# First mixture rebuilt: biases inside W1, halves read straight from PSUM, norm and gate per 1024 tokens

**Profiler page.** The page is one execution under the profiler, slowest core; times in us unless marked ns, Lnnn a source line. Parts: engine busy times, 40 slices in busy tenths (PEclk is TensorE's granted clock), DMA queues, the critical chain, the costliest instruction groups (busy, mean ns, idle before and its releaser), DMA issues. The chain is left out here.

```text
span 2049.1 us, 36683 instructions
## 1 busy us (share of the span) xinstructions
PE 1706.3 (83%) x12706; PEld 803.0 (39%) x12706; DVE 1599.0 (78%) x2938; ACT 918.1 (45%) x1258; POOL 590.7 (29%) x626
## 2 busy tenths in 40 slices
PE   5669999999993788888888567777886399999998
PEld 3423333323331465556555551222221144444443
DVE  6536877777776799999998468999997477777775
ACT  3546665666662776777777250001010323333331
POOL 3420000000000255555555410000002155555555
PEclk9879999999996999999999668999999599999999
DMA  7663454444533000000000160322210200000000
GB/s 259 249 149 93 120 138 121 130 121 120 130 82 103 1 1 0 0 0 0 0 0 1 68 261 33 129 79 80 74 74 12 68 6 10 10 10 10 10 10 16
DMA packets 88431, 142.56 MB, mean 70 GB/s; under 512 B 31728, under 2 KB 54896, under 8 KB 86928
## 3 DMA queue, kind: packets, MB, share of 16 engines
q1 hardware_dynamic: 87760, 140.79, 22.6%
q10 hardware_dynamic: 576, 0.53, 0.1%
HBM read 106.67 MB, written 34.60 MB: 69 GB/s over the span
## 5 line engine op out<-in xcount | busy, mean ns | idle before, releaser
L1461 PE MATMUL ps<-arena 128*128 128x128 f16 (+1 forms) x4608 | 565.8, 276 | 0.0
L1681 POOL TENSOR_TENSOR arena<-arena 128x512 f32<-128x512 f32 (+2 forms) x384 | 372.6, 970 | 319.0 <-DVE arena L1649 298.9
L1461 PEld LDWEIGHTS ps<-arena 128*128 128x128 f16 x4608 | 351.1, 100 | 240.5 <-issue 8.9
L1503 ACT ACTIVATE arena<-ps,arena 128x512 f32<-128x512 f32 x320 | 219.3, 685 | 271.4 <-PE ps L1428 190.2
L1235 DVE SCALAR_TENSOR_TENSOR arena<-arena,masks 128x1024 f32<-128x1024 f32 x256 | 320.5, 1327 | 6.3 <-PEq L1187 5.4
L648 ACT ACTIVATE arena<-ps 128x1024 f32<-128x1024 f32 x256 | 249.0, 1026 | 148.1 <-PE ps L574 148.1
L1204 PE MATMUL ps<-arena 128*32 128x512 f32 x2048 | 245.0, 623 | 70.8 <-DVE arena L1235 70.8
L1428 PE MATMUL ps<-arena 128*128 128x512 f16 x960 | 269.9, 392 | 38.7 <-ACT arena L1503 20.6
L1630 DVE TENSOR_TENSOR arena<-arena 128x512 f16<-128x512 f32 x320 | 241.8, 758 | 60.0 <-ACT arena L1508 57.0
L667 DVE TENSOR_SCALAR arena<-arena 128x1024 f32<-128x1024 f32 x256 | 170.5, 677 | 106.4 <-ACT arena L648 105.5
L1508 ACT CAST arena<-arena 128x512 f16<-128x512 f32 x320 | 197.8, 618 | 10.4
(11 more groups left out here) (156 smaller groups left out, 1802.3 us busy)
## 6 DMA issues: line engine op xcount, KB each, us to landing
arena<-rec_rows SPq DMA_DIRECT2D x256, 128.0 KB, 2.7
arena<-qk_parts SPq DMA_DIRECT2D x64, 256.0 KB, 4.0
arena<-gat_rows SPq DMA_DIRECT2D x8, 2048.0 KB, 7.2
qk_parts<-arena SPq DMA_DIRECT2D x8, 1024.0 KB, 4.4
gat_values<-arena SPq DMA_DIRECT2D x16, 512.0 KB, 2.8
arena<-gat_values SPq DMA_DIRECT2D x16, 512.0 KB, 8.5
x_res<-x SPq DMA_DIRECT2D x8, 512.0 KB, 7.4
arena<-adj SPq DMA_DIRECT2D x8, 512.0 KB, 8.8
```

The source lines that it names most:

```text
L1461: last = nc.tensor.matmul(k.bank2(bank)[:, at_col:at_col + n], h[:, u, hp, j, i * P:(i + 1) * P], w2[:, wp, j, piece * n:(piece + 1) * n], ...
L1503: nc.scalar.activation(h32[:, j % 2, :], k.ps[:, 4 + j % 2, :], (ACT.Relu, ACT.Gelu)[ex.layer], bias=b1[:, j:j + 1], scale=1.0 / WS).then_ ...
L1681: tt(y, y, prod[:, i % 2, width:2 * width], ALU.add).then_inc(sum_step, 1)
```

**Old kernel.**

| | us |
|---|---|
| median of 3 runs | 2047.88 |
| lowest, highest | 2047.31, 2056.36 |
| the profiled execution's own time | 2051.03 |
| its span | 2049.1 |
| busy in it: TensorE matmul, VectorE, ScalarE, POOL | 1706.3, 1599.0, 918.1, 590.7 |
| busy from 880 to 920 us, in the first mixture (40 us): TensorE, VectorE, ScalarE, POOL | 35.70, 36.81, 30.23, 22.82 |

**Task.**

```python
def _layernorm(x, axis=-1, eps=1e-05):
    m = jnp.mean(x, axis=axis, keepdims=True)
    v = jnp.var(x, axis=axis, keepdims=True)
    return (x - m) / jnp.sqrt(v + eps)
...
        gate_logits = x_flat @ Wg + bg + bias
        topk_vals, topk_idx = jax.lax.top_k(gate_logits, TOP_K)
        topk_w = jax.nn.softmax(topk_vals, axis=-1)
        combine = (jax.nn.one_hot(topk_idx, NUM_EXPERTS, dtype=x.dtype) * topk_w[..., None]).sum(axis=1)
        h = jax.nn.relu(jnp.einsum('td,edh->teh', x_flat, W1) + b1)
        y = jnp.einsum('teh,ehd->ted', h, W2) + b2
        out = jnp.einsum('ted,te->td', y, combine)
```

**Change tried.** The first mixture gets a function of its own, `experts0`; the second keeps `experts`. ScalarE's norm now gives `(x - mean) * rs + 1`, so that the 128 features of each token add up to 128, and the biases b1 and bg are folded into the weights: each row of W1 gets b1/128 less the column's mean added, which f32 matmuls with ones and two passes of VectorE do once. The hidden chunks are in three PSUM banks; ScalarE writes the high half straight from PSUM in f16, and VectorE makes the low half from the same bank. Statistics and gate are done for 8 tiles at a time, every second unit. b2 is added by one f32 matmul of the turned gate weights with a block-diagonal b2 for 4 tiles, which VectorE adds to x. The products have three buffers in place of two, and the loops are written out in place of a loop with registers.

```diff
-def weights0(k):
-    t = k.t
-    return ExpertWeights(k, 0, E * 256, t["L0_ffn_W1p"], t["L0_ffn_b1T"], t["L0_ffn_Wg"], [t["L0_ffn_bg"], t["L0_ffn_bias"]],
-                         t["L0_ffn_W2"], t["L0_ffn_b2"])
+class Experts0Weights:
+
+    HIDDEN = E * 256
+
+    def __init__(self, k):
+        t = k.t
+        self.arena = a = Arena(k)
+        self.K = self.HIDDEN // P
+        self.w1 = a.take([self.HIDDEN])
+        self.b1 = a.take([self.HIDDEN])
+        self.w2 = a.take([self.K, D])
+        self.wg = a.take([E])
+        self.bg = a.take([2, E])
+        self.b2 = t["L0_ffn_b2"]
+        row = lambda v, n: v.rearrange("(o e) -> o e", o=1).to_broadcast([P, n])
+        self.loads = [(self.w1, t["L0_ffn_W1p"]), (self.b1, row(t["L0_ffn_b1r"], self.HIDDEN)), (self.wg, t["L0_ffn_Wg"]),
+                      (self.bg[:, 0, :], row(t["L0_ffn_bg"], E)), (self.bg[:, 1, :], row(t["L0_ffn_bias"], E)),
+                      (self.w2, t["L0_ffn_W2"].rearrange("e (j p) d -> p (e j) d", p=P))]
...
+    T, G = 4, 8
+    TOK = T * P
+    UNITS, GROUPS = B * C // T, B * C // G
+    STEPS = 16
+    PRODS = 3
+    WS1, WS2, WSG = 8.0, 64.0, 64.0
+    PASSES = ((0, 0), (0, 1), (1, 0))
...
+    w1 = a.take([2, HIDDEN], F16)
+    w2 = a.take([2, K, D], F16)
+    wg = a.take([2, E], F16)
+    ones = a.take([P])
+    b2_blocks = a.take([G * D])
+    key = a.take([E])
+    stats = a.take([G, 6])
+    tmp = a.take([3, G])
+    mean, ve, rs, offset = a.take([G]), a.take([G]), a.take([G]), a.take([G])
+    xn = a.take([G, D])
+    xT = a.take([4, 2, TOK], F16)
+    h = a.take([2, 2, K, TOK], F16)
+    prod = a.take([PRODS, E * D])
+    l = a.take([G, E])
+    at = a.take([G, E])
+    hot = a.take([2, G, E])
+    top = a.take([2, G])
+    pick = a.take([G])
+    q = a.take([2, G])
+    w = a.take([2, G, E])
+    wT = a.take([P])
...
+    H_BANKS = (4, 5, 6)
+    AUX_BANK = 7
+    TURN_AT, LOGITS_AT, GATE_FROM, EXP_AT, TURN_W_AT, BIAS_AT = (8, 10), 1, 2, 7, 11, (13, 15)
...
+    def norm_batch(n):
+
+        return n // 2 + 1 if n % 2 == 0 and n // 2 + 1 < GROUPS else None
+
+    def gate_group(n):
+
+        return (n + 1) // 2 if n % 2 and (n + 1) // 2 < GROUPS else None
...
+            def sum_columns():
+                pe.wait_ge(consts_made, E + 1)
+                for i in range(4):
+                    last = nc.tensor.matmul(k.ps[:, i, :], ones, ex.w1[:, i * 512:(i + 1) * 512], start=True, stop=True)
+                last = nc.tensor.matmul(k.ps[:, 4, 0:E], ones, ex.wg, start=True, stop=True)
+                last.then_inc(cols_summed, 1)
+
+            def turn(m):
+                pe.wait_ge(xn_done, T * (m + 1))
+                if m:
+                    pe.wait_ge(xlo_done, m)
+                if m >= 2 and m % 2 == 0:
+                    pe.wait_ge(bias_added, m)
+                for i in range(T):
+                    last = nc.tensor.transpose(k.ps[:, AUX_BANK, i * P:(i + 1) * P], xn[:, (T * m + i) % G, :], k.ident[:])
+                last.then_inc(turned, 1)
+
+            def hidden(m, j):
+                c = K * m + j
+                if j == 0:
+                    pe.wait_ge(xlo_done, m + 1)
+                if c >= 3:
+                    pe.wait_ge(lo_done, c - 2)
+                for n, (wp, xp) in enumerate(PASSES):
+                    last = nc.tensor.matmul(k.ps[:, H_BANKS[c % 3], :], w1[:, wp, j * P:(j + 1) * P], xT[:, m % 4, xp, :],
+                                            start=(n == 0), stop=(n == 2))
+                last.then_inc(h_made, 1)
...
+            def turn_w(g):
+                pe.wait_ge(gate_step, GATE_STEPS * (g + 1))
+                nc.tensor.transpose(k.ps[0:G * E, AUX_BANK, 0:P], w[:, g % 2].rearrange("p g e -> p (g e)"),
+                                    k.ident[:]).then_inc(w_turned, 1)
+
+            def bias(g, i):
+                if g == 0:
+                    pe.wait_ge(b2_loaded, 16 * G)
+                pe.wait_ge(wT_done, g + 1)
+                if i:
+                    pe.wait_ge(bias_added, 2 * g + i)
+                nc.tensor.matmul(k.ps[:, AUX_BANK, :], wT[0:G * E, :], b2_blocks[0:G * E, i * 512:(i + 1) * 512],
+                                 start=True, stop=True).then_inc(bias_made, 1)
+
+            def outputs(n, i, quarter):
+                t = T * n + i
+                bank = 2 * (t % 2)
+                if quarter == 0:
+                    pe.wait_ge(lo_done, K * (n + 1))
+                    if t >= 2:
+                        pe.wait_ge(prod_done, t - 1)
+                for j in range(quarter * K // 4, (quarter + 1) * K // 4):
+                    for p, (hp, wp) in enumerate(PASSES):
+                        last = nc.tensor.matmul(k.bank2(bank)[:, (j // 2) * D:(j // 2 + 1) * D],
+                                                h[:, n % 2, hp, j, i * P:(i + 1) * P], w2[:, wp, j, :],
+                                                start=(j % 2 == 0 and p == 0), stop=(j % 2 == 1 and p == 2))
+                if quarter == 3:
+                    last.then_inc(y_made, 1)
+
+            pe.wait_ge(ex.loaded, 16 * len(ex.loads))
+            sum_columns()
+            for n in span:
+                b, g = norm_batch(n), gate_group(n)
+                if n == -1:
+                    pe.wait_ge(w_low, 3)
+                for s in range(STEPS):
+                    if 0 <= n + 1 < UNITS:
+                        hidden(n + 1, s)
+                    if n >= 0:
+                        outputs(n, s // 4, s % 4)
+                    if b is not None and s in TURN_AT:
+                        turn(2 * b + TURN_AT.index(s))
+                    if g is not None:
+                        if s == LOGITS_AT:
+                            logits(g)
+                        if s == TURN_W_AT:
+                            turn_w(g)
+                        if s in BIAS_AT:
+                            bias(g, BIAS_AT.index(s))
...
+            def high(m, j):
+                c = K * m + j
+                act.wait_ge(h_made, c + 1)
+                if j == 0 and m >= 2:
+                    act.wait_ge(y_made, T * (m - 1))
+                nc.scalar.activation(h[:, m % 2, 0, j, :], k.ps[:, H_BANKS[c % 3], :], ACT.Relu).then_inc(hi_done, 1)
+
+            def normalise(m):
+                act.wait_ge(offset_step, 2 * (m // 2 + 1))
+                if m >= 2:
+                    act.wait_ge(turned, m - 1)
+                for i in range(T):
+                    v = (T * m + i) % G
+                    nc.scalar.activation(xn[:, v, :], tile(T * m + i), ACT.Identity, bias=offset[:, v:v + 1],
+                                         scale=rs[:, v:v + 1]).then_inc(xn_done, 1)
+
+            def x_high(m):
+                act.wait_ge(turned, m + 1)
+                if m >= 4:
+                    act.wait_ge(h_made, K * (m - 3))
+                    act.wait_ge(logits_done, (m - 4) // 2 + 1)
+                nc.scalar.copy(xT[:, m % 4, 0, :], k.ps[:, AUX_BANK, :]).then_inc(xhi_done, 1)
...
+            def fold_biases():
+                s = Steps(dve, w_step)
+                dve.wait_ge(ex.loaded, 16 * len(ex.loads))
+                dve.wait_ge(cols_summed, 1)
+                s.did(stt(out=ex.w1, in0=k.ps[:, 0:4, :].rearrange("p a n -> p (a n)"), scalar=-1.0 / D, in1=ex.w1,
+                          op0=ALU.mult, op1=ALU.add))
+                s.wait()
+                s.did(stt(out=ex.w1, in0=ex.b1, scalar=1.0 / D, in1=ex.w1, op0=ALU.mult, op1=ALU.add))
+                s.did(tt(ex.bg[:, 0, :], ex.bg[:, 0, :], ex.bg[:, 1, :], ALU.add))
+                s.wait()
+                s.did(tt(ex.bg[:, 0, :], ex.bg[:, 0, :], k.ps[:, 4, 0:E], ALU.subtract))
+                s.wait()
+                s.did(stt(out=ex.wg, in0=ex.bg[:, 0, :], scalar=1.0 / D, in1=ex.wg, op0=ALU.mult, op1=ALU.add))
...
+            def x_low(m):
+                dve.wait_ge(xhi_done, m + 1)
+                tt(xT[:, m % 4, 1, :], k.ps[:, AUX_BANK, :], xT[:, m % 4, 0, :], ALU.subtract).then_inc(xlo_done, 1)
+
+            def low(m, j):
+                c = K * m + j
+                dve.wait_ge(hi_done, c + 1)
+                stt(out=h[:, m % 2, 1, j, :], in0=k.ps[:, H_BANKS[c % 3], :], scalar=0.0, in1=h[:, m % 2, 0, j, :],
+                    op0=ALU.max, op1=ALU.subtract).then_inc(lo_done, 1)
+
+            def gate(g):
+                s = Steps(dve, gate_step, GATE_STEPS * g)
+                v = g % 2
+                dve.wait_ge(logits_done, g + 1)
+                if g:
+                    dve.wait_ge(exp_done, g)
+                if g >= 2:
+                    dve.wait_ge(prod_done, G * (g - 1))
+                    dve.wait_ge(w_turned, g - 1)
+                scores = logits_ps
...
+            def add_bias(g, i):
+                dve.wait_ge(bias_made, 2 * g + i + 1)
+                x = k.x[:, G * g + T * i:G * g + T * (i + 1), :].rearrange("p c f -> p (c f)")
```

(77 more changed lines are left out.)

150 lines of the change are left out of this document (added).

**Forecast.** VectorE was taken to bound the first mixture; 3.9 us less a unit times 16 is 62 us, less about 5 us of longer prologue: 2048 - 57 = 1991 us, 8 times in 10 between 1968 and 2018.

**After the run.** The kernel now needs 4.2% less time.

| | before | after |
|---|---|---|
| median, us (4 runs each) | 2048.65 | 1963.69 |
| lowest to highest | 2047.31 to 2056.36 | 1959.93 to 1970.68 |
| ratio, 95% interval | | 0.9579, 0.9551 to 0.9608 |
| first mixture, in the profiled execution | 495.7 | 410.7 |

The change made the kernel 4.2% faster, 85 us.

The account below looks back on a forecast made before the run.

Parts of the forecast that it names:

- That VectorE bounded the old stage: First mixture's steady part: VectorE, busy 36.8 of 40 us, sets the pace of about 29 us a unit; TensorE could go faster.
- ScalarE loses its second pass: First mixture: ScalarE no longer makes a second pass over the hidden chunks; no saving in us was given for it.
- The saving on the subtractions, 12.6 to 10.9 us a unit: First mixture, VectorE: sixteen low halves a unit read PSUM at 0.678 us instead of SBUF at 0.785 us.
- VectorE's work falls from 28 to 23 us a unit: First mixture: VectorE's total after cheaper subtractions, norm moved to ScalarE, gate and statistics shared by two units, bias added.
- With the present ratio of VectorE's work to pitch I get 25.2 us a unit: First mixture: two engines at 23 us overlap imperfectly, so a unit takes 25.2 us, 3.9 us less, times 16 is 62 us.
- TensorE's 23.3 us: First mixture: TensorE's remaining work a unit after losing the bias matmuls, 8 a unit at 0.38 us each, partly overlapped.
- The prologue, 5 us back: Start of the first mixture: f32 column sums, two folds over 2048 columns and a broadcast load add about 5 us.
- The slower side, banks held until VectorE has read them: First mixture: TensorE waits for held hidden banks; 30 us a unit, about 2066 us; slower by over 0.5% given 0.03.

**Why the prediction was right in direction and too small.**

**The main cause.** The hidden layer's halves no longer go through SBUF. With that way alone put back into the changed kernel (f32 copy in SBUF, second pass on ScalarE, subtraction from SBUF) the mixture took 470.4 us instead of 410.7, that is 59.7 us longer, against 85.0 us gained. It has two halves, and each was run alone: ScalarE's second pass alone cost 25.1 us, VectorE's subtraction from SBUF alone 34.3 us. With this part, the gate for 8 tiles, the norm's move and the bias matmuls all undone together, the kernel took 1.000 (0.998 to 1.0019) times the time of the kernel before, 80.7 of the 85.0 us; alone, the others cost 15.0, 7.4 and 21.2 us. The four alone add up to 103 us, presumably because they partly fill the same slack. The 59.7 us are what this part is worth in the company of the others: on the kernel before, alone, it gained 10 us.

**That VectorE bounded the old stage: held only in part.** VectorE was indeed the busiest engine, 363.2 of 400 us, and TensorE waited for it. The wait that mattered most was one in each unit, 3.1 of TensorE's 3.9 us of idle time: the first outputs need the unit's last low half. Around 920 us in the old timeline, the last hidden chunk had left TensorE at 919.0 us, and its low half was there at 923.3 us, behind an f32 buffer that was not free, ScalarE's second pass and VectorE's gate instructions. The row of the old bias matmuls among the forecast's own rows (33.6 us idle before them in 330 us, ended by the low half) was this wait, and the sum made nothing of it. The stage was a chain of three engines, each waiting for the next. From 720 to 1000 us ScalarE waited 47.2 us for VectorE to free the f32 buffer and VectorE 17.5 us for ScalarE. Work added up by engine doesn't see that: I had let ScalarE's second pass count for nothing ("ScalarE loses its second pass" stood beside the sum and not in it), and put back by itself into the changed kernel it cost 25 us.

**The saving on the subtractions, 12.6 to 10.9 us a unit: right number, wrong weight.** They do take 0.686 us now. I priced 1.7 us a unit on VectorE and nothing else. The mean of 0.785 us hid that the median was 0.684 us and that some took up to 1.66 us, as this row of the kernel before shows (smallest, median and largest, in ns, from 720 to 1020 us):

```profile
L1630 DVE TENSOR_TENSOR arena<-arena x163: 675/684/1657, 722.2 to 1018.0; 128x512 f16<-128x512 f32 x163
```

In that stretch all 22 that took over 0.8 us began while POOL was at work. The long ones hold up everything behind them, and POOL pays too: its four additions a tile took 3.79 us before (1.647, 0.808, 0.674 and 0.656 us) and 2.91 us after (1.268, 0.732, 0.459 and 0.455 us). With only these subtractions read from SBUF again, from a fixed block, a unit took 25.9 us instead of 23.6.

**VectorE's work falls from 28 to 23 us a unit: added up wrongly.** The forecast's own terms are 1.7 us on the subtractions, 1.6 on the norm and 4.4 on gate and statistics, less 0.7 for the bias: 7.0 us, and 28 less 7.0 is 21, not 23. Measured by busy time, times the unit, it was 26.2 us before and 19.6 us after, 6.6 us less, so the terms were near and their sum was not. The 28 us were themselves too high, since they added up instructions that overlap. And for the gate I carried waits for POOL as if they were work: in the old timeline one gate instruction of 128x32 took 1.26 us at 904.48 us, while POOL was adding, and 0.19 us at 909.52 us, while it was not. The busy time of 26.2 us has such waits in it too.

**"With the present ratio of VectorE's work to pitch I get 25.2 us a unit": the step that failed.** The unit is 23.6 us. The step let VectorE set the pace of the new kernel as it had seemed to set that of the old one, and TensorE sets it: TensorE is busy 314.4 of 320 us, 23.2 us a unit, and its idle time fell from 3.9 to 0.4 us a unit. The forecast had 23.3 us for TensorE beside 23 us for VectorE. With VectorE's terms added up rightly, 21 us, TensorE would have stood out as the higher floor, and the forecast should have been that floor and a small addition. The ratio was not of one kind with the work either: 25.2 us is about what VectorE's busy share gives (36.8 of 40 us makes 25.0), while the work as it was counted there, 28 of 29.1 us, would have given 23.9 us, near the truth for no good reason. The runs confirm TensorE's part from both sides: some 1.5 us more of matmuls in each unit made it 1.25 us longer, 1.1 us more for VectorE (the norm put back) only 0.3 us.

**TensorE's 23.3 us: right in size, partly by luck.** Of the 5.2 us that a unit lost, 3.5 us are less idle time and 1.7 us less busy time of TensorE. The old bias matmuls, which the forecast took off, are some 1.5 to 1.7 us, but the new f32 bias matmul, which it did not name for TensorE, is 1.1 us (15.7 us in 350 us, nearly 15 units). Against it stands the clock, which it did not name either. The granted clock was 0.97 on average from 720 to 1120 us before and 1.00 after. With its two levels, 1.00 and 0.50, that is an estimate of 27 of 400 us at half clock, up to 1.0 us of TensorE's time in each unit.

In sum the units gave 78.3 us where 62 were forecast, 16 of the 28 us that were missed; the other 12 are the next item.

**The prologue, 5 us back: right, but made up for at once.** Up to the first hidden matmul it took 18.85 us after and 13.65 us before, 5.2 us more, as forecast. But the unit that follows has hidden steps only, and there the short way to the halves counts undiluted: 19.2 us after, 25.0 us before. I had not priced that unit by itself, nor the tail, which lost another 6.2 us: in the old one TensorE had waited 3.7 us for a low half and then taken 5.3 us for 48 matmuls that take 2.84 us at full clock.

**The slower side, banks held until VectorE has read them: a real cost, but no danger to the gain.** With two banks in place of three the mixture took 19.5 us longer, but the kernel was still faster than before, at 1988.24 us or 0.969 times its time. The direct way alone on the old kernel with its two banks gained 10 us instead of 60 and was not slower either.

**What to carry to other kernels.**

When an engine's mean time for one operation is above its median, look at the spread first and ask who else runs then: an average of 0.785 us that is 0.684 us with a tail of 1.7 us is a wait in disguise. Its price can't be read from the mean; with these reads from SBUF again the tail was 0.22 us on each of 256 subtractions, 57 us of VectorE's time, and the mixture grew by 34.3 us. Add up each engine's floor, check the sum against its own terms, and take the highest. Here, with TensorE the highest and VectorE busy 83% of the time, 0.4 us a unit came on top; the ratio of the old bottleneck did not carry over to the new one. Look for the wait that stands once in each unit: 3.1 us for the last piece of a chain was most of what TensorE lost. An operand that is read straight from PSUM saves a pass but holds its bank longer, so count banks along with it: the same part was worth 60 us with three banks and a relieved VectorE, and 10 us without.

**What the runs showed of the hardware.**

VectorE and POOL hold each other up when VectorE has both its inputs in SBUF. A 128x512 subtraction with both inputs in SBUF took 669 to 1762 ns (median 693), and every one above 0.8 us (78 of 181) began while POOL was at work, though not every one that began so was long. With one input in PSUM it took 674 to 693 ns in all of 202, beside the same POOL code, and POOL's 128x512 addition took 1.27 us instead of 1.57. The Trainium skill, in "GPSIMD Engine Reference", section "Specifications", states that the SBUF interfaces are shared with VectorE, with contention for VectorE instructions that have two SBUF inputs or run in a two-port mode; the runs agree for the two inputs in SBUF, and with one of the inputs in PSUM they show none of it.

The subtraction itself is not slower from PSUM: 684 ns against 693 ns from SBUF in the median. The Trainium skill, in "VectorE: DVE Perf Modes", section "Rules for kernel authors", offers for elementwise work on a matmul's output either the slower mode of a PSUM source or a copy to SBUF first when many operations follow. For this subtraction with two inputs, one of them f32, the copy brought nothing in the duration, and cost 59.7 us with all that hung on it.

TensorE's granted clock was 1.00, its upper level of 2.4 GHz, in the steady part after, and 0.97 on average before (0.91 to 1.00 in stretches of 40 us). The old timeline shows one drop, to 0.50 from 925 to 928 us. It follows a wait of 3.07 us at the start of a unit, and three matmuls, in part at the lower clock, took 1.22 us where they take 0.81 us at full speed:

```profile
923.42 0.60 PE L1454 MATMUL ps<-arena 128*128 128x512 f16 x2 [3.07 <-DVE arena L1630]
...
924.53 1.22 PE L1428 MATMUL ps<-arena 128*128 128x512 f16 x3
...
928.99 0.81 PE L1428 MATMUL ps<-arena 128*128 128x512 f16 x3
```

The engine had stood still just before, and it was back at full speed within 5 us. In 400 us before, there were eight such drops for some fourteen of these waits, so not each wait brought one. In the changed kernel, where no wait of TensorE in this stretch is above 0.3 us, there is none, nor is there one in the two runs that put ScalarE's half or VectorE's half back alone, whose longest waits are 1.7 us. So the clock explains neither the 25.1 nor the 34.3 us; with both halves back the drops were there again (0.91 to 1.00).
